# Adjacency stage: TensorE's loop over ten blocks written out, with bounds and last transposes moved into the preceding block

### What is the reference?

```python
_o = jnp.argsort(dst, stable=True)
src, dst = src[_o], dst[_o]
...
agg = jax.ops.segment_sum(x[src], dst, num_segments=x.shape[0])   # = A @ x, A[d, s] = number of edges s -> d
h = x + agg
```

### What does the change do?

TensorE's loop over blocks becomes ten copies of its code. The two bounds of block b+1 are loaded after the first six tiles of block b, with a constant address; before, they were loaded right ahead of the block, with an address from the loop's register. The third group of transposes of a block (two of ten squares) is done after the first six tiles of the next block but one; the first two groups stay behind the next block's closing matmul. The inner loop over the remaining tiles of a block, and the code of all other engines, stay.

```diff
-                def count_block(b, p):
-
-                    first = pe.value_load(table[0:1, bass.ds(5 * b + 3, 1)], min_val=1, max_val=(NT + 1) * (ET + RING))
-                    end = pe.value_load(table[0:1, bass.ds(5 * b + 4, 1)], min_val=1, max_val=(NT + 1) * (ET + RING))
+                def visits(b):
+
+                    first = pe.value_load(table[0:1, 5 * b + 3:5 * b + 4], min_val=1, max_val=(NT + 1) * (ET + RING))
+                    end = pe.value_load(table[0:1, 5 * b + 4:5 * b + 5], min_val=1, max_val=(NT + 1) * (ET + RING))
+                    return first, end
...
+                def turn_group(b, g):
+
+                    t0, n = GROUPS[g]
+                    q = (3 * b + g) % 2
+                    pe.wait_ge(counts_copied, b + 1)
+                    pe.wait_ge(turned_copied, 3 * b + g + 1)
+                    for t in range(n):
+                        last = nc.tensor.transpose(pT[q][0:TP, t * TP:(t + 1) * TP],
+                                                   counts[b % 2][:, (t0 + t) * TP:(t0 + t + 1) * TP], k.IDENT[0:TP, 0:TP])
+                    last.then_inc(turned, 1)
+
+                first, end = visits(0)
+                for b in range(NT):
+                    p = b % 2
                     pe.wait_ge(block_taken, b + 1)
...
+                    count_tiles(p, first, True)
+                    following = visits(b + 1) if b + 1 < NT else None
+                    if b >= 2:
+                        turn_group(b - 2, 2)
                     with pe.Fori(first + RING, end, RING) as n:
-                        count_tiles(n, False)
+                        count_tiles(p, n, False)
                     nc.tensor.matmul(pA[p][0:TP, 1278:1280], zeros[:, 0:TP], zeros[:, 0:2], start=False, stop=True,
                                      skip_group_check=True).then_inc(block_mm, 1)
...
+                    if b:
+                        for g in range(2):
+                            turn_group(b - 1, g)
+                    if following:
+                        first, end = following
+                turn_group(NT - 2, 2)
+                for g in range(3):
+                    turn_group(NT - 1, g)
```

More of the change, by code:

```diff
@@ L262, in _ @@
                 pe.sem_inc(hot_used, ET + RING)
-                def count_block(b, p):
-                    first = pe.value_load(table[0:1, bass.ds(5 * b + 3, 1)], min_val=1, max_val=(NT + 1) * (ET + RING))
-                    end = pe.value_load(table[0:1, bass.ds(5 * b + 4, 1)], min_val=1, max_val=(NT + 1) * (ET + RING))
-                    pe.wait_ge(block_taken, b + 1)
[L270 to L280, removed]
+                def visits(b):
+                    first = pe.value_load(table[0:1, 5 * b + 3:5 * b + 4], min_val=1, max_val=(NT + 1) * (ET + RING))
+                    end = pe.value_load(table[0:1, 5 * b + 4:5 * b + 5], min_val=1, max_val=(NT + 1) * (ET + RING))
+                    return first, end
@@ new lines, in count_tiles @@
+                def count_tiles(p, n, opening):
+                    for s in range(RING):
+                        pe.wait_ge(hot_ready, n + s + 1)
+                        for c0, w in SPANS:
+                            out = pA[p][0:TP, c0 * 256 // 250:c0 * 256 // 250 + w * 256 // 250]
+                            last = nc.tensor.matmul(blocks5(out), hot_dst[:, s * TP:(s + 1) * TP],
+                                                    five(hot_src[:, s * N + c0:s * N + c0 + w]),
+                                                    start=opening and s == 0, stop=False, skip_group_check=True)
+                        last.then_inc(hot_used, 1)
@@ L283, in count_block @@
                     nc.tensor.matmul(pA[p][0:TP, 1278:1280], zeros[:, 0:TP], zeros[:, 0:2], start=False, stop=True,
                                      skip_group_check=True).then_inc(block_mm, 1)
[L286 to L295, removed]
```

### What does the profiler show before the change?

The page is one execution under the profiler, slowest core; times in us unless marked ns, Lnnn a source line. Parts: engine busy times, 40 slices in busy tenths (PEclk is TensorE's granted clock), DMA queues, the critical chain, the costliest instruction groups (busy, mean ns, idle before and its releaser), DMA issues. The chain is left out here.

```text
span 1632.6 us, 23066 instructions
## 1 busy us (share of the span) xinstructions
PE 1446.8 (89%) x7478; PEld 1086.1 (67%) x7479; DVE 735.8 (45%) x1438; ACT 644.4 (39%) x1118; POOL 353.6 (22%) x339
## 2 busy tenths in 40 slices
PE   5988799869999837899999999985999999989998
PEld 3565355636666625778788787875877788778833
DVE  6978540473000244765774775678531222223300
ACT  0123222534555423675775775764311222221100
POOL 0000000005222574011111111110022455653100
PEclk9999899958999967899999999997999999999999
DMA  3000695125666761143434343350143556554211
GB/s 95 0 0 0 270 409 222 40 95 186 207 218 198 212 175 52 26 58 51 58 58 64 39 64 46 45 148 28 51 124 92 182 183 217 194 177 112 57 32 31
DMA packets 114375, 184.39 MB, mean 113 GB/s; under 512 B 23264, under 2 KB 45792, under 8 KB 114305
## 3 DMA queue, kind: packets, MB, share of 16 engines
q0 software_dynamic: 39952, 72.72, 20.3%
q1 hardware_dynamic: 74333, 110.73, 19.6%
q10 hardware_dynamic: 20, 0.00, 0.0%
HBM read 95.01 MB, written 70.41 MB: 101 GB/s over the span
## 5 line engine op out<-in xcount | busy, mean ns | idle before, releaser
L1232 POOL DMA_DIRECT2D X<-OUTS x70 | 59.3, 848 | 365.4 <-ACT OUTS L1383 296.0
L1296 DVE TENSOR_TENSOR PTL<-turn,PTH 125x1000 fp32r<-125x1000 f32 (+1 forms) x160 | 121.9, 803 | 35.2 <-ACT PTH L1396 34.6
L275 PE MATMUL pA<-hot_src,hot_dst 125*125 125x500 bf16 (+1 forms) x576 | 112.9, 354 | 22.3 <-DVE hot_src L232 22.3
L1275 DVE CUSTOM_DVE_ANT_0 PROB<-score,NM 125x1250 f32<-125x1250 f32 x80 | 116.4, 1455 | 16.1 <-PE score L1478 16.0
L1396 ACT ACTIVATE PTH<-turn 125x1000 fp32r<-125x1000 f32 (+1 forms) x160 | 102.1, 691 | 52.5 <-PE turn L1513 52.2
L993 DVE SCALAR_TENSOR_TENSOR X<-RES,m_WEIGHT,X 125x512 f32<-125x512 f32 x40 | 30.0, 752 | 202.1 <-DMA RES<-m_rows_out,m_INDEX 202.0
L1101 PEld LDWEIGHTS mbank<-SLOTST,W 128*128 128x128 f32 x752 | 91.7, 195 | 41.8 <-issue 40.7
L1513 PE MATMUL turn<-IDENT,PROB 125*125 125x125 f32 x800 | 106.5, 282 | 9.2 <-DVE PTL L1296 8.8
L1375 ACT ACTIVATE PROB<-PROB,TOP 125x1250 f32<-125x1250 f32 x80 | 107.3, 1341 | 15.6 <-DVE TOP L1275 14.8
L275 PEld LDWEIGHTS pA<-hot_src,hot_dst 125*125 125x125 bf16 x576 | 72.6, 140 | 60.9 <-DVE hot_src L232 33.8
L1513 PEld LDWEIGHTS turn<-IDENT,PROB 125*125 125x125 f32 x800 | 99.0, 195 | 17.7 <-issue 17.0
(11 more groups left out here) (377 smaller groups left out, 2876.4 us busy)
## 6 DMA issues: line engine op xcount, KB each, us to landing
X<-OUTS POOLq DMA_DIRECT2D x70, 250.0 KB, 4.0
W<-w SPq DMA_DIRECT2D x32, 512.0 KB, 4.5
WRAW<-out_w POOLq DMA_DIRECT2D x16, 1024.0 KB, 7.4
f_rows_in<-BLANK SPq DMA_DIRECT2D x2, 7424.0 KB, 50.9
m_rows_out<-BLANK SPq DMA_DIRECT2D x1, 14080.0 KB, 38.0
SLOTS<-f_rows_in SPq DMA_DIRECT2D x50, 256.0 KB, 2.7
m_rows_out<-OUT SPq DMA_DIRECT2D x47, 256.0 KB, 3.5
f_rows_out<-BLANK SPq DMA_DIRECT2D x1, 6912.0 KB, 44.7
```

The lines of the kernel that those rows point to most:

```text
L275: last = nc.tensor.matmul(blocks5(out), hot_dst[:, s * TP:(s + 1) * TP], five(hot_src[:, s * N + c0:s * N + c0 + w]), start=opening and s ...
L1275: nc.vector.tensor_tensor_reduce(out=five(PROB[u % 3][:, :]), in0=blocks5(score[0:TP, 0:1280]), in1=five(k.NM[:, u % NT, :]), scale=1.0, s ...
L1296: nc.vector.tensor_tensor(pt_tiles(PTL, u, t0, n), turn_tiles(t0, n), pt_tiles(k.PTH, u, t0, n), ALU.subtract).then_inc(prob_low, 1)
```

### How long did it take before?

| | |
|---|---|
| time, median of 3 runs | 1633.6 us (1626.99 to 1635.74) |
| profiled execution, its own time / span | 1634.4 us / 1632.6 us |
| mean granted TensorE clock | 0.948 |
| busy over the span | PE 89%, DVE 45%, ACT 39%, POOL 22% |
| L275 matmuls pA (count a tile) | 576, 354 ns each, 112.9 us busy |
| L232 DVE hot_src (source one-hots) | 192, 543 ns each, 104.3 us busy |
| first and last matmul of L275 | 20.8 us and 160.7 us |

### What did the forecast say?

The prediction took VectorE to bound the adjacency stage: of its 18.1 us waiting for TensorE at most 14.3 us could go, 9 to 10 us expected, plus some tenths in the tail, giving 1624 us, between 1615 and 1632 us.

### What happened to the run time?

The kernel now needs 0.97% less time.

| | before | after |
|---|---|---|
| time, median | 1634.44 us (6 runs, 1626.99 to 1638.37) | 1618.14 us (6 runs, 1612.59 to 1620.13) |
| ratio to before | | 0.9903, 95% interval 0.988 to 0.9926 |
| span of the profiled execution | 1632.6 us | 1617.0 us |
| the stretch: from first counting matmul to last closing matmul | 20.82 to 160.81 = 140.0 us | 20.43 to 146.86 = 126.4 us |
| first matmul of the next stage | 175.60 us | 161.76 us |

The kernel is faster by 12 to 20 us (the interval times 1634.44). It was forecast at 1624 us, between 1615 and 1632 us. In the two traces the next stage starts 13.8 us earlier; the other 1.8 us of the spans' difference arise behind it, where the work is the same.

The account below looks back on a forecast made before the run.

Parts of the forecast that it names:

- VectorE sets the pace, so only its standing still counts: Adjacency stage: VectorE needs 0.62 us a tile, TensorE 0.55, so only VectorE's 18.1 us in 18 waits for TensorE count.
- The pause of VectorE at a boundary follows TensorE's lag: Between blocks: VectorE stands 1.75 us where TensorE lags, but 0.42 us at the first boundary, where TensorE had caught up.
- Most of TensorE's idle time before a block is its two loads: Block's end: most of TensorE's idle 1.76 us after its transposes is the two loads of bounds; one-hots are long written.
- TensorE goes on after eight transposes, 1.1 us: Boundary after the change: TensorE starts the next block after eight transposes, 1.1 us, just when its first pair is there.
- The loads come six tiles later and the ring covers them: Inside a block: loads and two transposes, about 1.5 us, hidden by six slots (3.7 us), leaving about 1 us lag.
- At most 14.3 us, I expect 9 to 10: Stage's gain: 3.8 of VectorE's 18.1 us idle must stay; with half the lag left, about 5 us more stay.
- The slower side, pauses for instructions of ten written-out copies: Block boundaries: instruction pauses beyond the ring's 3.7 us, 1 us more at nine, give 1643 us; slower by over 0.5%: 0.05.

### Why was the prediction right, and where its reasons were wrong?

**The main cause.** TensorE's way from the closing matmul of a block to the first matmul of the next was cut from 3.1 to 3.7 us to 0.98 to 1.03 us (at the first boundary from 1.63 to 0.55 us), from 28.7 us to 8.5 us over nine boundaries. From the third block on that way was on the path: TensorE took its tiles at 0.55 us each without waiting for one. The stage from the first counting matmul to the last closing one fell from 140.0 to 126.4 us (126.0 in a second trace), and the next stage starts 13.8 us earlier. That is less than the 20.2 us taken from the gaps, because the blocks themselves became 6.6 us longer in sum, although they lost 3.1 us of low clock: from the third on they now hold two transposes, the stop for the loads and short waits for VectorE. The median fell by 16.3 us, ratio 0.9903 (0.988 to 0.9926); the forecast was 1624 us within 1615 to 1632 us. That the time fell into the range is in part luck: the forecast took the gain from VectorE's idle time, while most blocks were bound by TensorE's gaps, as the next paragraph shows.

**"VectorE sets the pace, so only its standing still counts": wrong for eight of ten blocks.** It holds for the first two, of 54 and 24 tiles, where TensorE's rows show waits for one-hots. In the blocks of 12 and 18 tiles TensorE entered 3.1 to 3.7 us late with a full ring waiting for it and, at 0.55 us a tile against VectorE's 0.62 us, never caught up. The step compared the engines' rates inside a block and left out what TensorE does between blocks: 12 tiles cost VectorE 7.4 us, but TensorE 6.45 us and a gap of 3.7 us, a period of 10.16 us (110.23 to 120.39 us):

```profile
120.39 0.16 PE L283 MATMUL pA<-zeros 125*125 125x2 bf16 x1
```

With VectorE's loads of bounds taken out of the boundary and TensorE left as it was, the kernel took 1631.53 us against 1632.29 us (ratio 0.9995, 0.9982 to 1.0008): VectorE stood 16.9 us for slots instead of 18.1 us, and two blocks of twelve tiles still closed after 10.17 and 9.62 us, as before (10.16 and 9.62 us). Its pauses were slack. With the whole change in place the same edit gave 7.3 us (1617.61 to 1610.28 us): there they were on the path.

**The pause of VectorE at a boundary follows TensorE's lag: right, but by another way.** The trace's records of register instructions show VectorE's three loads of bounds there, each 0.30 us long and 0.71 us from one to the next, and 2.36 to 2.39 us from the first load to the next one-hot. VectorE's sequencer goes on while its datapath still works through what is queued, so the pause is 2.4 us less this lead. At the first boundary the loads began 1.97 us before the last one-hot ended (51.58 and 53.55 us): a pause of 0.42 us. At 108.11 us they began 0.61 us before its end: a pause of 1.75 us. The sequencer had little lead there because it was waiting for slots: in the records its last tests of the slots (105.63 to 107.23 us) come 0.53 us apart, which is the pace at which TensorE frees them, and not VectorE's 0.62 us. The Trainium skill, page "TensorE: Matmul & The Clock Gate", section "Architectural detail: the array is 16× 32×32, not 1× 128×128", gives VectorE a queue of 8 instructions; two a tile, that would be four tiles or 2.5 us by the pace of 0.62 us, an estimate. The largest lead seen here, 1.97 us, does not contradict it.

**"Most of TensorE's idle time before a block is its two loads": right.** With VectorE's loads out of the way the trace puts the same 1.77 us down to "issue". Each load takes 0.30 us in the records, and 0.75 to 0.79 us from one to the next; at 112 us the two take 1.40 us of the idle 1.76 us, from the start of the first to the end of the check behind the second. The Trainium skill, page "DMA: Bandwidth & Descriptors", section "Latency and other measured facts", states a floor of about 600 ns for a `tensor_load`, without saying from what memory. The records here, which call the load TENSOR_LOAD, show 0.30 us for the instruction, so the measurement decides; nearer to the page's number is what a load takes up of the sequencer with the instructions around it.

**"TensorE goes on after eight transposes, 1.1 us": right.** It is 0.98 to 1.03 us.

**"The loads come six tiles later and the ring covers them": half right, and a cost that was underrated.** In their new place the loads stop TensorE for up to 0.70 us in front of the third group of transposes, where its sequencer reaches them only when the last of the six tiles is issued, and its array runs dry. The stop seems to hang on VectorE's lateness: with VectorE's loads spread as well it was, from the third block on, 0.21 us in one block and absent in seven. With the loads left ahead of the block and only the group moved, the stage took 124.2 us, against 126.4 and 126.0 us with both moved: there the sequencer loads while the array does eight transposes that nothing holds up, and the gap grows only from 1.0 to 1.3 us. So the best part of the gain needs only the loop written out and the two transposes moved, which wait for ScalarE; moving the loads on top gives 2 us back in the stage as long as VectorE's loads stand at the boundary. What the loads' place is worth with VectorE's loads spread was not run. In whole kernels the two are too close to tell apart (ratio 0.9888, 0.9862 to 0.9914, with the group alone moved, and 0.9903 and 0.9932 with both).

**"At most 14.3 us, I expect 9 to 10": the mis-sized term.** The ceiling was VectorE's idle sum of 18.1 us less nine pauses of 0.42 us (3.8 us), and the expectation was that about 5 us of it above 3.8 us would stay. What stayed was 6.6 us, 2.8 us above; by this sum the stage would gain 11.5 us, and it gained 13.6 us. The near agreement is not proof of the step: whatever shortens the stage shortens VectorE's idle time too, because its work is the same. A stage that could go on shrinking by 5 us more, as it did with VectorE's loads spread, was outside the reasoning.

**Left out: TensorE's clock.** Behind two of the old gaps the granted clock was 0.56 to 0.57 for some 3 us, which made the blocks 1.66 and 1.43 us longer, 3.1 us. In none of the kernels with gaps of 3.0 us and less did it fall between these blocks; with TensorE left as it was and its gaps of 3.2 and 3.7 us, it fell once. These are one or two traces of each kernel, and the same gaps gave two falls in one trace and one in the other, so how much of the medians' difference is the clock is not shown.

**The slower side, pauses for instructions of ten written-out copies: not seen.** With the loop written out and nothing moved, the next stage starts 6.1 us earlier, not later, and every gap behind the first is 2.96 to 3.03 us. The gaps lost 3.7 us in sum, the turn back of the loop and address arithmetic, and the blocks lost the low clock.

**What stays open.** The median gained 16.3 us and the stage 13.8 us. Behind the stage the profiled spans of all eight traces hold between 1450 and 1457 us with the same work, in no order with the changes; the trace of before is at the upper end (1457.0 us). I take the other 2.5 us for that scatter: in the other pairs of traces and medians the median moved between 3.7 us less and 4.6 us more than the start of the next stage. On another chip, with 1627.89 us before and 1617.61 us after, the medians of the whole change differ by 10.3 us. No run settles it.

### What carries over to other kernels?

Which engine bounds a producer and consumer pair is read from the whole period of a block, gap and all, and not from the two rates inside it: an engine that is faster a tile can still be the limit if the blocks are too short for it to catch up. A row that blames the other engine for an idle time is checked by asking when that engine had really finished. Loads of registers and loop turns belong behind work that is already issued and that nothing holds up; in the middle of a stream that the sequencer is only just ahead of, they stop the array.

### What was not expected of the hardware?

- A load of one value from SBUF into a register takes 0.30 us on TensorE and VectorE alike, but from the start of one to the start of the next it is 0.64 to 0.70 us (TensorE, constant address), 0.71 us (VectorE, address from a register) or 0.75 to 0.79 us (TensorE, address from a register).
- The turn back of a loop over blocks cost TensorE 0.5 us (gaps of 3.7 against 3.2 us).
- The granted clock fell to 0.57 and 0.56 after gaps of 3.2 and 3.7 us in which TensorE still did ten transposes; after six others of the same length in the same trace it did not fall.
